# Softmax attentions: two heads per output row group, and the rotated sum on GpSimd

### Which function is being tuned?

```python
q, k, v = (x @ w + b).reshape(b, l, NH, HD)          # for each of the three
q, k = apply_rope(q), apply_rope(k)                  # first*cos - second*sin, second*cos + first*sin
scores = einsum('bnqh,bnkh->bnqk', q, k) / sqrt(HD)
attn = softmax(where(causal, scores, min))
ctx = einsum('bnqk,bnkh->bnqh', attn, v).transpose(0, 2, 1, 3).reshape(b, l, D)
return ctx @ wo_w + wo_b
```

### What does the change do?

Two heads share a row group of 32 rows: the second head of a pair takes weights that begin 16 columns earlier in V, so that it adds to rows 16 to 31 and adds zeros to rows 0 to 15. The output is 256 columns wide instead of 512, its copy is halved, four transposes instead of eight follow, and the division is one instruction instead of two. Apart from that, the sum of the two rotated products is made by GpSimd, ahead of its residual rows.

```diff
@@ -226,6 +226,13 @@
             pool.tensor_tensor(c.xres[:], c.X[:, s], w["bo2"][:].unsqueeze(1).broadcast_to((P, T, P)), ALU.add)\
                 .then_inc(e["xres"].sem, 1)
 
+        def rotate(s):
+            pool.wait_ge(e["t12"].sem, e["t12"].at(s))
+            if s > 0:
+                pool.wait_ge(e["lo"].sem, e["lo"].at(s - 1))
+                pool.wait_ge(e["hi"].sem, e["hi"].at(s - 1))
+            pool.tensor_tensor(c.rot[:], c.t12[:, 0], c.t12[:, 1], ALU.add).then_inc(e["rot"].sem, 1)
+
         def causal(s, n):
 
             pool.wait_ge(e["probs"].sem, e["probs"].at(s, n + 1))
@@ -262,6 +269,8 @@
                     causal(k, j)
                 if j == 0 and self.experts_first and k < 0:
                     self.experts_first.pool_gathers(pool, k + 3)
+                if j == 0 and self.live(k + 2):
+                    rotate(k + 2)
                 if j == 0 and self.live(k - 1):
                     residual_rows(k - 1)
                 if j == 3 and self.kind == "latent" and self.live(k + 3):
@@ -436,16 +445,16 @@
                 pe.wait_ge(e["qm"].sem, e["qm"].at(s + 1))
             else:
                 pe.wait_ge(e["ot"].sem, e["ot"].at(s, 1))
+            V = [c.V[:, s % 3, t].rearrange("p h i -> p (h i)") for t in range(T)]
             for b in range(2):
-                r = 2 * pr + b
+                starts = [ROWS * (4 * g + 2 * pr + b) - ROWS // 2 * b for g in range(G)]
                 for g in range(G):
-                    pe.matmul(c.O[g * ROWS:(g + 1) * ROWS, 0, b * L:(b + 1) * L],
-                              c.V[:, s % 3, 0, 4 * g + r, :], c.probs[:, 3 * pr + g // 2, b, 2 * (g % 2):2 * (g % 2) + 2, :],
-                              start=True, stop=False, skip_group_check=True)
+                    pe.matmul(c.O[g * ROWS:(g + 1) * ROWS, 0, 0:L], V[0][:, starts[g]:starts[g] + ROWS],
+                              c.probs[:, 3 * pr + g // 2, b, 2 * (g % 2):2 * (g % 2) + 2, :],
+                              start=b == 0, stop=False, skip_group_check=True)
                 for g in range(G):
-                    mm = pe.matmul(c.O[g * ROWS:(g + 1) * ROWS, 0, b * L + P:(b + 1) * L],
-                                   c.V[:, s % 3, 1, 4 * g + r, :], c.probs[:, 3 * pr + 2, b, g, :],
-                                   start=False, stop=True, skip_group_check=True)
+                    mm = pe.matmul(c.O[g * ROWS:(g + 1) * ROWS, 0, P:L], V[1][:, starts[g]:starts[g] + ROWS],
+                                   c.probs[:, 3 * pr + 2, b, g, :], start=False, stop=b == 1, skip_group_check=True)
             mm.then_inc(e["pv"].sem, 1)
 
         def out_transposes(s):
@@ -457,8 +466,8 @@
             else:
                 pe.wait_ge(e["ctx"].sem, e["ctx"].at(s - 1))
             for t in range(T):
-                for r in range(G):
-                    mm = pe.transpose(c.A[:, t, r * P:(r + 1) * P], c.OT[:, r, t * P:(t + 1) * P], c.ident[:])
+                for pr in range(2):
+                    mm = pe.transpose(c.A[:, t, 0:L].rearrange("p (g a i) -> p g a i", g=G, a=2)[:, :, pr, :], c.OT[:, pr, t * P:(t + 1) * P], c.ident[:])
             mm.then_inc(e["ctx_ps"].sem, 1)
 
         def ctx_transposes(s):
@@ -587,7 +596,7 @@
             act.wait_ge(e["pv"].sem, e["pv"].at(s, pr + 1))
             if s > 0:
                 act.wait_ge(e["ctx_ps"].sem, e["ctx_ps"].at(s - 1))
-            act.copy(c.OT[:, 2 * pr:2 * pr + 2].rearrange("p r l -> p (r l)"), c.O[:, 0]).then_inc(e["ot"].sem, 1)
+            act.copy(c.OT[:, pr], c.O[:, 0, 0:L]).then_inc(e["ot"].sem, 1)
 
         def ctx_copy(s):
             act.wait_ge(e["ctxt_ps"].sem, e["ctxt_ps"].at(s))
@@ -671,13 +680,6 @@
                 dve.scalar_tensor_tensor(c.t12[:, sw, j, :], c.A[:, sw, j * L:(j + 1) * L], w["bqk"][:, sw, j:j + 1],
                                          c.trig[:, self.layer, sw, :], ALU.add, ALU.mult).then_inc(e["t12"].sem, 1)
 
-        def rotate(s):
-            dve.wait_ge(e["t12"].sem, e["t12"].at(s))
-            if s > 0:
-                dve.wait_ge(e["lo"].sem, e["lo"].at(s - 1))
-                dve.wait_ge(e["hi"].sem, e["hi"].at(s - 1))
-            dve.tensor_tensor(c.rot[:], c.t12[:, 0], c.t12[:, 1], ALU.add).then_inc(e["rot"].sem, 1)
-
         def round_lo(s):
             dve.wait_ge(e["hi"].sem, e["hi"].at(s))
             if s > 0:
@@ -723,14 +725,12 @@
             if s > 0:
                 dve.wait_ge(e["ctx"].sem, e["ctx"].at(s - 1))
                 dve.wait_ge(e["ctxt_ps"].sem, e["ctxt_ps"].at(s - 1))
-            dve.reciprocal(c.rinv[:], c.A[:].rearrange("p t (r g i) -> p t r g i", r=G, g=G)[:, :, :, :, HD])\
-                .then_inc(e["rinv"].sem, 1)
+            heads = c.A[:, :, 0:L].rearrange("p t (n i) -> p t n i", i=ROWS // 2)
+            rinv = c.rinv[:].rearrange("p t a b -> p t (a b)")
+            dve.reciprocal(rinv, heads[:, :, :, HD]).then_inc(e["rinv"].sem, 1)
             dve.wait_ge(e["rinv"].sem, e["rinv"].at(s))
-            for t in range(T):
-                sums = c.A[:, t].rearrange("p (r g i) -> p r g i", r=G, g=G)[:, :, :, 0:HD]
-                out = c.ctx_sb[:, t, :].rearrange("p (g r d) -> p r g d", g=G, r=G)
-                dve.tensor_tensor(out, sums, c.rinv[:, t].unsqueeze(3).broadcast_to((P, G, G, HD)), ALU.mult)\
-                    .then_inc(e["ctx"].sem, 1)
+            dve.tensor_tensor(c.ctx_sb[:].rearrange("p t (n d) -> p t n d", d=HD), heads[:, :, :, 0:HD],
+                              rinv.unsqueeze(3).broadcast_to((P, T, NH, HD)), ALU.mult).then_inc(e["ctx"].sem, T)
 
         def residual(s):
             dve.wait_ge(e["out_ps"].sem, e["out_ps"].at(s))
@@ -750,7 +750,6 @@
                 if j == 0:
                     if self.live(k + 2):
                         products(k + 2, 1)
-                        rotate(k + 2)
                 elif j == 1:
                     if self.live(k + 2):
                         round_lo(k + 2)
```

### Where does the old version spend its time?

The page is one execution under the profiler, slowest core; times in us unless marked ns, Lnnn a source line. Parts: engine busy times, 40 slices in busy tenths (PEclk is TensorE's granted clock), DMA queues, the critical chain, the costliest instruction groups (busy, mean ns, idle before and its releaser), DMA issues.

```text
span 1581.0 us, 32355 instructions
## 1 busy us (share of the span) xinstructions
PE 1301.0 (82%) x11776; PEld 1035.0 (65%) x11776; DVE 949.9 (60%) x2545; ACT 748.0 (47%) x1338; POOL 598.4 (38%) x945
## 2 busy tenths in 40 slices
PE   4899999894199279999998656888868999998887
PEld 3666666672199257777775444656538999996577
DVE  3577777734377466887786493232225666665856
ACT  1356566523144136666555343576644555553332
POOL 0144444423633754455554342565540110102423
PEclk9699999955599568999999795797868999998989
DMA  8200000000122300000000000000000000000001
GB/s 270 79 1 2 1 1 2 1 1 12 62 68 65 96 16 2 1 2 1 2 2 2 1 1 1 1 2 1 2 1 1 1 2 2 1 2 1 1 21 34
DMA packets 32684, 30.24 MB, mean 19 GB/s; under 512 B 4672, under 2 KB 29328, under 8 KB 31888
## 3 DMA queue, kind: packets, MB, share of 16 engines
q1 hardware_dynamic: 30480, 23.98, 4.9%
q0 software_dynamic: 2048, 4.20, 0.9%
HBM read 17.95 MB, written 10.22 MB: 18 GB/s over the span
## 4 chain that ended last, share of the span: by engine, by line
PE 66%; DVE 12%; POOL 8%; issue 8%; ACT 4%; DMA 1%; SPq 0%; POOLq 0%; DVEq 0%; ACTq 0%
PE O L1657 8%; PE S L378 7%; PE A L332 4%; PE O L442 4%; PE O L890 3%; PE O L2135 3%; PE S L1639 2%; PE A L354 2%; PE A L355 2%; PE S L871 2%; PE S L1641 2%; PE S L1640 2%; PE S L368 2%; PE O L446 2%; POOL rstd L177 2%
## 5 line engine op out<-in xcount | busy, mean ns | idle before, releaser
L237 POOL TENSOR_SCALAR_AFFINE_SELECT probs<-probs 128x512 f32<-128x512 f32 (+1 forms) x192 | 151.1, 787 | 381.7 <-ACT probs L583 381.7
L583 ACT ACTIVATE probs<-S 128x1024 f32<-128x1024 f32 x192 | 196.8, 1025 | 164.4 <-PE S L378 164.2
L693 DVE TENSOR_REDUCE nm<-S 128x4 f32<-128x1024 f32 x128 | 156.3, 1221 | 69.6 <-PE S L378 68.2
L1725 ACT ACTIVATE probs<-S,eb 128x256 f32<-128x256 f32 x256 | 107.6, 473 | 117.5 <-PE S L1641 117.5
L173 POOL TENSOR_TENSOR ve<-mv,eps 128x2 f32<-128x2 f32 x112 | 22.0, 197 | 355.4 <-DVE mv L165 355.4
L1657 PE MATMUL O<-ew,probs 128*128 128x128 f32 x1024 | 137.8, 277 | 0.3 <-ACT probs L1725 0.2
L1657 PEld LDWEIGHTS O<-ew,probs 128*128 128x128 f32 x1024 | 125.0, 191 | 5.2 <-ACT probs L1725 3.5
L949 ACT ACTIVATE probs<-S 128x1024 f32<-128x1024 f32 x96 | 94.5, 1023 | 44.6 <-PE S L871 44.3
L811 POOL TENSOR_SCALAR_AFFINE_SELECT probs<-probs 128x512 f32<-128x512 f32 (+1 forms) x96 | 74.9, 789 | 103.7 <-ACT probs L949 103.7
L378 PEld LDWEIGHTS S<-KS,QS 32*128 32x128 f32 x1024 | 75.1, 193 | 57.9 <-issue 57.9
L378 PE MATMUL S<-KS,QS 32*128 32x256 f32 (+1 forms) x1024 | 111.7, 317 | 0.0
(11 more groups left out here) (380 smaller groups left out, 3392.1 us busy)
## 6 DMA issues: line engine op xcount, KB each, us to landing
ew<-in_w SPq DMA_DIRECT2D x2, 2048.0 KB
moe_rows<-zeros SPq DMA_DIRECT2D x1, 2944.0 KB, 11.7
probs<-moe_rows SPq DMA_DIRECT2D x23, 128.0 KB, 2.5
ew<-in_w SPq DMA_DIRECT2D x2, 1024.0 KB
out<-X SPq DMA_DIRECT2D x16, 128.0 KB, 1.8
moe_made<-ctx_sb SPq DMA_DIRECT2D x12, 128.0 KB, 1.8
moe_made<-ctxT SPq DMA_DIRECT2D x11, 128.0 KB, 1.8
probs<-in_spread SPq DMA_DIRECT2D x1, 1024.0 KB, 5.0
```

The costliest lines, as they stand in the source:

```text
L237: pool.affine_select(block, block, [[0, heads], [1, P]], ALU.is_ge, 0.0, base=0, channel_multiplier=-1)\
L583: act.activation(c.probs[:, n].rearrange("p b g l -> p b (g l)"), c.S[:, 1], ACT.Exp, scale=self.scale)\
L693: dve.tensor_reduce(c.nm[:, 1, 2 * pr:2 * pr + 2, 2 * u:2 * u + 2], c.S[:, 0].rearrange("p b (g k) -> p b g k", g=2), AX.X, ALU.max, negat ...
L1725: act.activation(w["h"][:, x % 2, j], c.S[:, x % 2, bank, col:col + L], ACT.Relu, bias=w["b1"][:, x * self.NJ + j:x * self.NJ + j + 1]).th ...
```

### How long did it take before?

| quantity | before |
|---|---|
| median time | 1574.0 us |
| profiled execution, time | 1582.82 us |
| profiled execution, span | 1581.0 us |
| mean granted TensorE clock | 0.874 of full speed |
| TensorE matmul busy | 1301.0 us (82%) |
| VectorE busy | 949.9 us (60%) |
| ScalarE busy | 748.0 us (47%) |
| GpSimd busy | 598.4 us (38%) |

### What happened to the run time?

Run time went up by 3.8%.

The changed kernel took 1634.72 us (median of four, 1622.72 to 1641.14) against 1574.58 us for the kernel before: a ratio of 1.0379, 95% interval 1.0336 to 1.0421. It is slower by about 60 us.

A forecast was written before the change was run, and what follows sets the result against it. TensorE was taken to bound the two softmax attentions. A gain of 16 x 0.1 us, about 2 us with the drained pipeline ends and bounded near 3 us, gave 1572 us, range 1565 to 1578.

The forecast's parts named there:

- That wait grows instead: First softmax attention: some 0.5 us of TensorE saved by four dropped transposes only lengthens its 1.14 us wait for the context.
- I expect nothing: Second (latent) attention: the four dropped transposes run into TensorE's 0.66 us wait for ScalarE's copy of xT; no gain.
- The sum of the rotated products has slack on GpSimd: First attention: GpSimd's sum takes at most 1.46 us, ready some 0.3 us before ScalarE's rounding starts, so costs nothing.
- VectorE's sum stood beside scores that end at the same time: First attention: removing VectorE's 0.69 us sum ahead of the row maxima frees about 0.1 us at most, once per sequence.
- the single division saves 0.1 us: Context product, last link of the chain to TensorE's wait: two instructions of 0.49 us together become one, saving 0.1 us.
- the halved copies on ScalarE save 0.2 us at no gain: ScalarE's halved output copies save about 0.2 us each, where ScalarE waits for TensorE anyway.
- The way to the other side that was named: GpSimd add over 1.8 us, rounding 0.5 us late in all 32 sequences: 1588 us; slower by over 1% had chance 0.05.

### Why was the prediction wrong?

Its forecast was 1572 us, 1565 to 1578; measured were 1634.72 us against 1574.58.

The main cause of the outcome is TensorE's clock. The change drops four of the eight output transposes per sequence, and with them TensorE's work around a wait that lasts as long as before. In the first softmax attention TensorE was then idle 0.45 and 1.13 us within about 2.6 us, where it had been idle 1.14 us; in the second, one wait grew from 0.66 to 1.10 us. Behind these waits the granted clock fell from 2.4 to 1.2 GHz in nearly every round, for 3 to 7 us, in stretches where it had been 1.00 throughout; the mean there became 0.87 in most windows. With four transposes added back whose output is never read, and all else of the change kept, the kernel took 1577.73 us, 1.0059 of before instead of 1.0379, and the clock was 1.00. That is some 50 of the 60 us. The rest, 0.6 to 0.7% of the time, is the price of the sum on GpSimd: with the sum put back on VectorE as well, the kernel was 0.9984 of before (0.995 to 1.0019).

Point by point:

- "That wait grows instead": the 0.5 us of TensorE that the four dropped transposes save turn into a longer wait, and so are worth nothing. This is the step that failed. That they turn into idle time was foreseen, in both attentions (in the first it came as a new wait for the row maxima, while the one for the context stayed at 1.13 us), but more idle time on the engine that bounds the stage was priced at zero. The stretch from the first to the last output matmul grew from 295.1 to 316.9 us in the first attention and from 265.2 to 295.4 us in the second; with the four extra transposes it was 288.1 and 266.1 us. The page "TensorE: Matmul & The Clock Gate" of the Trainium skill, section Part 1, says that the default state is throttled and that activity releases it; the traces agree, at 0.50 behind the wait and 1.00 with the extra transposes.
- "I expect nothing" in the second attention, where the dropped transposes run into TensorE's wait for the copy of xT. It failed in the same way. With four extra transposes just ahead of the wait for the context in both attentions, the clock held in the first; in the second TensorE does not wait there, the clock stayed at 0.84 to 0.92, and the kernel took 1592.04 us. Moved, in the second, into the wait for xT, they gave 1.00 and 1578.38 us.
- The sum of the rotated products has slack on GpSimd, and costs nothing. In a steady round it held: 1.27 us against the bound of 1.46, finished 0.5 us ahead of the rounding on ScalarE. It failed at the start of the second attention, which was not looked at. There GpSimd has gathers ahead of the sum, ScalarE waited 8.33 us for it instead of 0.82, and the stretch between the attentions grew by 6.3 us. The sum moved alone, with all else as before, made the kernel 1.0072 of before (1.0042 to 1.0102).
- VectorE's sum stood beside scores that end at the same time, so removing it frees next to nothing; the single division saves 0.1 us; the halved copies on ScalarE save 0.2 us at no gain. All held (0.42 us instead of 0.49 for the division, 0.38 instead of 0.59 for the copy), and so small that with the sum on VectorE and eight transposes the kernel was 0.9984 of before (0.995 to 1.0019).
- The way to the other side that was named, a sum on GpSimd of over 1.8 us that starts the rounding 0.5 us late in every round, did not happen: it took 1.27 us. Its terms also do not fit each other. In the trace of the kernel before the products are ready at 210.15 and the rounding starts at 212.03, so a sum of 1.9 us would only begin to delay it, and 0.5 us late would need 2.4 us.

What stays open: moved alone, the sum costs about 12 us by the medians (1582.44 against 1570.49 us in the same runs), and the stretch between the attentions holds about 6 us of it. ScalarE's waits for the sum grew by 10.3 us (from 4.8 to 15.1), all at the starts of the two attentions, 9 us of them at the start of the second; how much of that lengthens the kernel beyond the 6 us was not shown. No kernel had five, six or seven transposes, so how much of the added work was needed is not known. That idle time in this stretch makes the clock fall is shown by filling it; how much idle time is too much was not measured.

### What carries over to other kernels?

Work taken off TensorE in front of a wait is not free when the wait stays: compare TensorE's idle time around the wait before and after, and look at the granted clock of that stretch in short windows before counting on a gain. If the clock turns out to hang on it, a few transposes or matmuls that nobody reads, put into the wait where TensorE really stands, may hold it. Here four per sequence did, at no price that could be told (1.0068 of before with them and the sum on GpSimd, 1.0072 with that sum alone). When work moves to another engine, check its queue at the start and the end of the pipeline as well as in a steady round.

### What did the runs show of the hardware?

A few tenths of a microsecond of idle time in a round of 18 us decided between a granted clock of 1.00 and 0.87 on average, and the price was above the idle time: 0.44 us more waiting in the second attention came with a round 1.5 us longer (18.24 to 19.77 us). Transposes, with their weight loads, held the clock: it was 1.00 with four more of them and 0.87 without. And TensorE's busy time rose by 42 us (1301.0 to 1342.9) while 128 of its matmuls were gone, as those at half clock take longer: a stacking matmul took 0.41 us there and 0.28 us at full clock.
